# Expert blocks of a mixture: gathers that leave out slots without a token

## The edit

Empty slots get the index 4096 in place of 0, by constants that are lower by 4096 and an addition of 4096 in the last step of `dispatch`. The gather is given the last valid row as a bound and told to leave out indices beyond it. The four row buffers move from `big1` to `big2`, and POOL clears them once during `dispatch`; a left-out row keeps what its buffer held.

```diff
+NO_TOKEN = 4096.0
@@ dispatch
+        @block.gpsimd
+        def _(pool):
+            for room in slot_rows(m):
+                nc.gpsimd.memset(room, 0.0)
@@
-            nc.vector.tensor_copy(slot_token, m.ps[:, 6 * BANK:6 * BANK + TABLE])
+            nc.vector.tensor_scalar(slot_token, m.ps[:, 6 * BANK:6 * BANK + TABLE], NO_TOKEN, None, ALU.add)
+def slot_rows(m):
+
+    flat2 = m.big2[:, :, :].rearrange("p a b -> p (a b)")
+    return [flat2[:, 4096 + i * D:4096 + (i + 1) * D] for i in range(4)]
@@ run_blocks
-    xr = [flat1[:, 3072 + i * D:3072 + (i + 1) * D] for i in range(ROUND)]
+    xr = slot_rows(m)
@@
-                pool.indirect_dma_start(xr[r], None, x_rows, bass.IndirectOffsetOnAxis(ap=idx[r], axis=0)).then_inc(
-                    gathered[r], 16)
+                pool.indirect_dma_start(xr[r], None, x_rows, bass.IndirectOffsetOnAxis(ap=idx[r], axis=0),
+                                        bounds_check=N - 1, oob_is_err=False).then_inc(gathered[r], 16)
@@ lay_out
-    rc[:, 352:364] = np.arange(NROWT)[None, :] * ROWT + np.arange(P)[:, None]
+    rc[:, 352:364] = np.arange(NROWT)[None, :] * ROWT + np.arange(P)[:, None] - NO_TOKEN
```

## The computation

```python
expert_weights, expert_indices = lax.top_k(softmax(x2 @ router_w), 2)   # x2: 1104 x 256, 32 experts
order = jnp.argsort(expert_indices.reshape(-1))
xs = x2[tok]                                  # rows sorted by expert
gate = lax.ragged_dot(xs, wg, group_sizes)    # 256 -> 128
up = lax.ragged_dot(xs, wu, group_sizes)
ys = lax.ragged_dot(jax.nn.silu(gate) * up, wd, group_sizes)   # 128 -> 256
out = zeros.at[tok].add(ys * flat_w[order][:, None])
```

## Where the time went without the edit

| | |
|---|---|
| median of 3 runs | 1788.27 us (1787.66 to 1791.36) |
| profiled execution | 1796.7 us, span 1794.9 us |
| busy over the span | PE 79%, DVE 49%, ACT 33%, POOL 29% |
| gathers of the expert blocks (L1433) | x80, 995 ns of POOL each, 708.2 to 882.2 us |
| gather, issue to landing | 3.5 / 5.1 / 8.4 us (least, median, most) |
| load of 128 KB of weights, issue to landing | 4.7 us (median) |
| store of 128 result rows, issue to landing | 4.5 us (median) |

### Its profile

One profiled execution on the slowest core, in us unless ns is written; L12 is line 12 of the kernel. 1 busy time (PEld: TensorE's weight loads), 2 busy tenths in 40 slices (PEclk: granted clock), 3 DMA queues, 4 the chain that ended last, 5 costly groups with the idle time before them and its releaser, 6 DMA issues. The chain is left out here.

```text
span 1794.9 us, 24498 instructions
## 1 busy us (share of the span) xinstructions
PE 1413.8 (79%) x8068; PEld 973.4 (54%) x8137; DVE 886.8 (49%) x2106; ACT 589.8 (33%) x1374; POOL 517.2 (29%) x726
## 2 busy tenths in 40 slices
PE   6999988577676756777569989899898835548998
PEld 4766665233333435666548677666665523335555
DVE  2222234799999767333262368613222366664222
ACT  2434434544454211222220235351342112222333
POOL 1000001266656301666376055100002145441000
PEclk9999998799999965999955979999799956677999
DMA  6101034000000012899712000200001000000000
GB/s 245 57 33 51 29 123 182 1 0 1 0 1 0 0 73 76 276 296 310 226 44 59 24 1 0 94 1 1 0 24 62 32 1 1 2 1 1 1 0 26
DMA packets 57522, 105.73 MB, mean 59 GB/s; under 512 B 11820, under 2 KB 34572, under 8 KB 55004
## 3 DMA queue, kind: packets, MB, share of 16 engines
q1 hardware_dynamic: 37084, 79.05, 12.4%
q0 software_dynamic: 9408, 15.59, 3.6%
q10 hardware_dynamic: 10944, 9.97, 1.6%
HBM read 78.67 MB, written 25.85 MB: 58 GB/s over the span
## 5 line engine op out<-in xcount | busy, mean ns | idle before, releaser
L1048 POOL TENSOR_TENSOR s<-s,wa 128x690 f32<-128x690 f32 (+1 forms) x96 | 160.0, 1667 | 106.7 <-DVE s L1079 104.0
L979 PE MATMUL ps<-s,ident 128*128 128x345 f32 (+1 forms) x384 | 146.1, 503 | 55.5 <-POOL s L1048 37.1
L1079 DVE TENSOR_TENSOR_SCAN s<-s,ps 128x690 f32<-128x690 f32 (+1 forms) x96 | 160.4, 1672 | 1.3 <-DVE ps L1069 0.3
L1014 ACT ACTIVATE s<-big,small 128x340 f32<-128x340 f32 (+1 forms) x192 | 104.1, 592 | 105.9 <-DVE s L1079 105.9
L186 PE MATMUL ps<-pick,ident_bf 128*128 128x512 bf16 x279 | 104.9, 419 | 23.4 <-POOL big L2116 15.4
L1462 PE MATMUL ps<-big 128*128 128x128 f32 x616 | 88.4, 289 | 40.8 <-DMA big<-in_experts 33.6
L979 PEld LDWEIGHTS ps<-s,ident 128*128 128x128 f32 x384 | 67.6, 194 | 95.2 <-POOL s L1048 50.8
L186 PEld LDWEIGHTS ps<-pick,ident_bf 128*128 128x128 bf16 x348 | 35.3, 108 | 132.8 <-POOL big L2116 84.4
L1462 PEld LDWEIGHTS ps<-big 128*128 128x128 f32 x616 | 78.4, 199 | 49.8 <-DVE big L1517 29.7
L354 ACT ACT_TABLE_LOAD x15 | 19.2, 1283 | 212.2 <-PEq L98 212.2
L253 PE MATMUL ps<-big,wa 128*128 128x256 f32 (+1 forms) x352 | 86.3, 405 | 3.0 <-DVE h L2514 2.3
(11 more groups left out here) (330 smaller groups left out, 3072.2 us busy)
## 6 DMA issues: line engine op xcount, KB each, us to landing
big<-in_experts SPq DMA_DIRECT2D x80, 256.0 KB
y_rows<-zeros SPq DMA_DIRECT2D x1, 13312.0 KB, 37.3
big<-in_experts SPq DMA_DIRECT2D x80, 128.0 KB, 4.7
y_rows<-big ACTq DMA_DIRECT2D x76, 128.0 KB, 4.5
wa<-in_w SPq DMA_DIRECT2D x8, 1024.0 KB, 4.8
wb<-in_pick SPq DMA_DIRECT2D x1, 2048.0 KB, 15.4
wa<-in_fc_q SPq DMA_DIRECT2D x2, 1024.0 KB, 5.8
wb<-in_mw SPq DMA_DIRECT2D x1, 2048.0 KB, 8.1
```

What stands on the lines that cost most here:

```text
L979: ins = nc.tensor.matmul(m.bank(Y, width[g]), m.ident[:, :], seen[s % 2][:, e * width[g]:(e + 1) * width[g]], start=i == 0 and e == 0, sto ...
L1014: ins = nc.scalar.activation(tokens(decay[s % 2][:, e * width[g]:(e + 1) * width[g]])[:, :, 1:], tokens(delta[:, k, at[g]:at[g] + width[g] ...
L1048: nc.gpsimd.tensor_tensor(both(seen[s % 2], width[g]), both(state[s % 2], width[g]), c_rows[:, 2 * i:2 * i + 2, 0:width[g]], ALU.mult).the ...
L1079: nc.vector.tensor_tensor_scan(state[s % 2][:, 0:2 * width[g]], decay[s % 2][:, 0:2 * width[g]], inflow(s, width[g]), 0.0, ALU.mult, ALU.a ...
```

## Measured

Run time went down by 0.67%.

The changed kernel takes 1777.77 us (median of 4 runs, 1774.03 to 1778.76) beside 1788.55 us before: ratio 0.9933, interval 0.9915 to 0.9951, so 10.8 us faster, with 8.8 to 15.2 us by the interval. Measured again it took 1776.49 us beside 1792.74 us, ratio 0.9915, interval 0.9892 to 0.9938.

The account below looks back on a forecast made before the run. The prediction took DMA transfers to bound the expert blocks: 25 us of row copies saved, half of it on the busiest engine, left a 12 us gain, clears and constant costing nothing. It forecast 1776 us, from 1764 to 1791.

Parts of the forecast that it names:

- The transfers set the pace before.: Expert blocks, 705 to 900 us: weight loads, gathers and stores keep the DMA engines 86.3% busy, about 2.0 us a block.
- 57% of the row copies go.: Gathers of the expert blocks: only 4416 of 10240 slots hold a token; 57% of 43.9 us is 25 us.
- the fear of leftover descriptors: Gathers: skipped rows might leave short descriptors that save little; no size or chance of its own, slower 0.17 overall.
- Only half of the possible 25 us remains, since tokens lie in the low partitions and the busiest DMA engine keeps its rows.: Expert blocks: a weight load lands only when its slowest DMA engine is done; half the saving leaves 12 us.
- POOL is at risk only if the gather instruction doubles.: Gather on POOL, 995 ns of 1.37 us a block: doubled, 190 us and about 1803 us total; slower 0.17 overall.
- TensorE's 1.70 us a block, 129 us, leaves room for the whole 25 us.: Expert blocks: TensorE's own work, 1.70 us x 76 = 129 us, leaves room for the 25 us saving.
- The clears and the added constant cost nothing; later stages only start earlier.: Dispatch: four buffer clears run on idle POOL, the constant rides on an existing copy: nothing; later stages only start earlier.

Follow-up runs that it names:

- POOL relieved: Changed kernel, but DVE copies each block's index column and the bound's register is set once before the loop: 1775.02 us beside 1792.02 us, ratio 0.9901.

## Looking back

### Why the prediction was right, and for which reasons

The main cause: the change takes 6 MB of row copies out of transfers that set the pace of the expert blocks (the gathers fell from 10.49 to 4.55 MB), and the blocks then run faster until POOL, which issues the gathers, sets the pace at 2.03 us a block: the 80 gathers take 160.2 us from the first to the last start, 174.0 us before. With the rows put back alone, and everything else of the change kept, the kernel took 1791.51 us beside 1792.02 us before. The prediction of 1776 us, 12 us less than before, met a measured 1777.77 us, 10.8 us less. Its direction rests on a right mechanism. That the size came out so near is luck: the prediction halved a saving of 25 us because of an uneven load on the DMA engines, and what cut the gain to about that size was POOL's pace, which it took for a risk only if the instruction doubled.

- *The transfers set the pace before.* Right. With most of the weight bytes left out, the kernel before ran its 80 gathers in 154.6 us, not the 172.4 and 174.0 us of its two traces with all of them. After the change TensorE's wait for weights went from 33.6 to 1.2 us.
- *57% of the row copies go.* Right: 4.55 of 10.49 MB are left. A row left out costs the engines next to nothing: with every row left out the gathers still count 3840 packets, 48 a gather, but 0.05 MB and 1.2% of the DMA engines' time. So the fear of leftover descriptors was unfounded here.
- *Only half of the possible 25 us remains, since tokens lie in the low partitions and the busiest DMA engine keeps its rows.* This step failed: what cut the gain was POOL. With none of the rows copied, so that no DMA engine has any to keep, the changed kernel's gathers still took 160.2 us, 79 steps of 2.03 us, and so they did with most of the weights left out; with the register that slowed POOL set once outside the loop they took 154.5 us. Whether the busiest DMA engine would have cost something without POOL in the way is not shown. The Trainium skill's page DMA: Bandwidth & Descriptors, section The descriptor swizzle, gives for a 1 MiB transfer to 128 partitions that each of the 16 engines writes partitions of its own, the first 64 of the 128 by engines 0 to 7. No run here shows which engine serves which partition of a gather. Dealing the tokens evenly over 16 groups of partitions changed nothing in the stretch of the changed kernel (178.0 us beside 176.4 and 177.7 us), where POOL hides any effect. With POOL relieved the deal gave no gain either (178.2 beside 176.1 us), but it also raised TensorE's busy time from 1.70 to 1.89 us a block, which could hide one. With POOL relieved, leaving out all remaining rows took 5 us off the gathers (156.4 to 151.3 us): an uneven share of them can hardly have cost more.
- *POOL is at risk only if the gather instruction doubles.* It grew from 994 to 1044 ns, so that risk did not come. But the price given for POOL, 1.37 us a block, counted its busy time alone. With its issue gaps it needed 1.61 us before, and 2.03 us after, most of the difference being a register set anew for every gather: setting it once outside the loop gave 1.68 us. The 2.03 us lie below the 2.2 us a block at which the transfers had held the blocks, so the change still gained, but they are the new limit.
- *TensorE's 1.70 us a block, 129 us, leaves room for the whole 25 us.* The room was there, but less of it than busy time promised. With POOL relieved, no row copied and few weights loaded, the gathers still took 145.1 us, 1.84 us a block; that is 29 us below the 174.0 us of before, and 11 us above what 1.70 us a block gives. What makes up the 0.14 us a block wasn't isolated: the trace names the issue of TensorE's own weight loads and the landing of weights, which overlap. The limits lie close together: 145 us by the engines with hardly a transfer, about 154 to 156 us when POOL is made faster, 160 us by POOL, 172 to 174 us by the transfers of before.
- *The clears and the added constant cost nothing; later stages only start earlier.* Nothing speaks against it: with both in place and all rows copied the time was that of before, ratio 0.9995, and the slot table was written at 705.9 us, beside 706.8 and 705.6 us before. What follows the blocks kept its length, 888.5 us after and 889.3 us before.

Two things stay open. The stretch shrank by 16 to 18 us between the traces, the total by 10.8 us in one comparison and 16.2 us in the other; the runs of one kernel lie up to 15 us apart, and later stages alone differed by 8 us between kernels that have the same code there (881.8 and 889.6 us), the shorter ones with a higher granted clock (0.95 beside 0.88 from 1600 to 1700 us). And what holds the blocks at 154 to 156 us once POOL is quicker wasn't isolated: removing the last rows gave 5 us of it (156.4 to 151.3 us), most of the weights a further 6 (145.1 us).

### What to carry to other kernels

Leave rows out of an indirect gather where empty slots are many and the transfers set the pace; here 57% of the gathered rows were 11% of the stage's bytes, and leaving them out took some 17 us off its length. Before counting the gain, work out the period of every engine in the loop from start to start in the timeline, issue gaps included, since busy time alone hid 0.24 us of POOL's period here (1.37 and 1.61 us); the gain ends at the longest period that is left. A scalar operand given as a number to an instruction in a loop may become a register set each time: set it once outside (0.35 us a gather).

### What was not expected of the hardware

The DMA share was a poor gauge here of how near the transfers are to their limit. In the changed kernel with no rows copied, where POOL holds the pace (its gathers took 160.2 us, as they did with most of the weights left out too), the same 20 us read:

```profile
815.00:835.00 20.00, 17.41 (x123) 13.75 (x122) 7.13 (x20) 6.49 (x20) 14.06 (x31) 1.00 0.88 254
```

A share of 0.88 at 254 GB/s, beside 0.98 at 316 GB/s in the kernel before. So a fifth fewer bytes a second, with the pace set elsewhere, left the engines nearly as busy: q1 moved the same 31.47 MB of weights in both, for 49.1% of 195 us (95.7 us) before and 60.6% of 185 us (112.1 us; 690 to 875 us) without rows:

```profile
q1 hardware_dynamic: 23040, 31.47, 60.6%
q10 hardware_dynamic: 10944, 9.97, 15.5%
q0 software_dynamic: 3840, 0.05, 1.2%
```

The same packets took longer when there was less to move. A packet's recorded time is thus no fixed price, and what a transfer costs is found by taking it away.
